# Graph network on one core: dense rounds on alternating PSUM banks, and two norms without a mean

**Trace summary.** The page is one execution under the profiler, slowest core; times in us unless marked ns, Lnnn a source line. Parts: engine busy times, 40 slices in busy tenths (PEclk is TensorE's granted clock), DMA queues, the critical chain, the costliest instruction groups (busy, mean ns, idle before and its releaser), DMA issues.

```text
span 2411.1 us, 11874 instructions
## 1 busy us (share of the span) xinstructions
PE 814.4 (34%) x2563; PEld 407.9 (17%) x2563; DVE 1424.4 (59%) x1928; ACT 327.4 (14%) x428; POOL 1383.5 (57%) x1261
## 2 busy tenths in 40 slices
PE   9657888701000530000017777750000890000000
PEld 2123444301000210000003333320000660000000
DVE  9955666578120349944979999999507425384000
ACT  0055444410000001200020000001100230000000
POOL 7877777788677710773037775000870058437776
PEclk9879999955555765555555555555555895555555
DMA  3285333331000010101021221001001010100000
GB/s 99 73 341 169 104 108 104 95 136 54 1 14 2 13 57 34 27 11 59 0 77 40 44 47 41 19 8 54 10 13 55 34 30 7 61 16 24 25 24 19
DMA packets 74625, 129.55 MB, mean 54 GB/s; under 512 B 32541, under 2 KB 57758, under 8 KB 72166
## 3 DMA queue, kind: packets, MB, share of 16 engines
q1 hardware_dynamic: 24214, 69.63, 7.6%
q0 software_dynamic: 40064, 18.67, 5.4%
q10 hardware_dynamic: 10320, 40.98, 4.7%
HBM read 61.47 MB, written 57.58 MB: 49 GB/s over the span
## 4 chain that ended last, share of the span: by engine, by line
POOL 32%; DVE 29%; issue 16%; PE 11%; DMA 6%; ACT 5%; DVEq 1%; SPq 0%; POOLq 0%; ACTq 0%; PEldq 0%
POOL bufG L648 8%; POOL out L626 7%; POOL landing L653 6%; POOL cand_feeders L648 4%; PE ps L730 4%; DVE bufB L1924 3%; DVE bufB L1317 2%; DVE bufN L1936 2%; DVE bufA L1297 2%; DVE stats L1273 1%; POOL xd L636 1%; PE ps L781 1%; POOL messages L653 1%; DVE bufN L1266 1%; PE ps L788 1%
## 5 line engine op out<-in xcount | busy, mean ns | idle before, releaser
L648 POOL DMA_INDIRECT bufG<-edge_table,x_src_i x138 | 183.8, 1332 | 455.5 <-DMA edge_table<-xd 288.5
L881 PE MATMUL ps<-w2c_sb,bufN 65*128 65x384 f32 x392 | 266.3, 864 | 166.7 <-DVEq L1935 81.7
L614 POOL DMA_INDIRECT ring_rows<-edge_table,ring_idx x196 | 190.4, 972 | 190.5 <-DMA ring_idx<-src_slot_i 129.6
L626 POOL DMA_INDIRECT out<-ring_rows,ring_idx x196 | 198.6, 1013 | 119.0 <-DMA ring_rows<-xd 61.0
L636 POOL DMA_INDIRECT xd<-in_x,dst_i x196 | 222.2, 1134 | 65.4 <-issue 62.9
L614 POOL DMA_INDIRECT ring_rows<-node_records,ring_idx x196 | 202.5, 1033 | 61.4 <-issue 61.4
L881 PEld LDWEIGHTS ps<-w2c_sb,bufN 65*128 65x128 f32 x392 | 124.6, 331 | 307.3 <-issue 194.6
L653 POOL DMA_INDIRECT landing<-bufG,x_own_i x138 | 150.1, 1088 | 42.1 <-issue 42.1
L798 PE MATMUL ps<-bufB,link_f 128*128 128x32 f32 x10 | 3.2, 412 | 446.1 <-DVE bufB L1317 446.1
L1402 DVE TENSOR_TENSOR xs<-xs,bufG 128x1344 f32<-128x1344 f32 (+1 forms) x15 | 22.0, 1465 | 222.6 <-DMA bufG<-landing 222.2
L1035 ACT ACTIVATE bufA<-xd 128x1344 f32<-128x1344 f32 (+1 forms) x20 | 25.0, 1248 | 786.1 <-DVE xd L1339 786.1
(11 more groups left out here) (436 smaller groups left out, 2226.6 us busy)
## 6 DMA issues: line engine op xcount, KB each, us to landing
bufB<-in_x ACTq DMA_DIRECT2D x27, 512.0 KB, 3.4
out<-bufB ACTq DMA_DIRECT2D x25, 512.0 KB, 3.0
edge_table<-xd SPq DMA_DIRECT2D x12, 672.0 KB, 3.0
bufG<-landing SPq DMA_DIRECT2D x12, 672.0 KB, 6.0
node_records<-bufA SPq DMA_DIRECT2D x4, 1700.0 KB, 6.9
node_records<-bufG SPq DMA_DIRECT2D x4, 1700.0 KB, 10.1
bufN<-in_wt_cols ACTq DMA_DIRECT2D x30, 224.0 KB, 3.5
bufG<-in_x SPq DMA_DIRECT2D x4, 1600.0 KB, 11.6
```

What stands on the lines that cost most here:

```text
L614: pool.indirect_dma_start(ring_rows[:, h, c * width:(c + 1) * width], None, table, bass.IndirectOffsetOnAxis(ap=ring_idx[:, h, c:c + 1], a ...
L626: pool.indirect_dma_start(table, bass.IndirectOffsetOnAxis(ap=ring_idx[:, h, c:c + 1], axis=0), ring_rows[:, h, c * width:(c + 1) * width] ...
L648: pool.indirect_dma_start(dest(c), None, table, bass.IndirectOffsetOnAxis(ap=idx[:, c:c + 1], axis=0)).then_inc(landed, 16)
L881: mm(ps[:, k % 6, 0:R_DIM], hid[s][:, c * P:(c + 1) * P], w2c_sb[:], start=True, stop=True).then_inc(r_ready, 1)
```

**Starting point.**

| what | value |
|---|---|
| median of the timed runs | 2422.08 us |
| the profiled execution | 2412.87 us, span 2411.1 us |
| VectorE busy | 1424.4 us (59%) |
| GpSimd busy | 1383.5 us (57%) |
| TensorE busy | 814.4 us (34%) |
| ScalarE busy | 327.4 us (14%) |
| chain that ended last | GpSimd 32%, VectorE 29%, issue 16%, TensorE 11%, DMA 6%, ScalarE 5% |

**Computes.**

```python
edge_index = jnp.stack([src, dst])
x = _layernorm(x + _L0_gnn_ref(x, src, dst))          # 10 propagation steps
x = _layernorm(x + _L1_gnn_ref(x, attn_w, src, dst))  # attention: softmax over incoming edges
x = _layernorm(x + _L2_gnn_ref(x, edge_weight, edge_attr_3, edge_index, ...))  # convolution by edge
x = _layernorm(x + _L3_gnn_ref(x, edge_index, W1, b1, W2, b2))  # two graph convolutions with self-loops
```

**Modification.** In the dense rounds the sum of round i goes to banks 4 and 5 or 6 and 7 by the parity of i; both halves of the hidden units go through banks 2 and 3, one after the other. The transposes back, the square and the last norm of round i-1 are done within round i. The identity's product is gone: VectorE copies the sum out of PSUM, adding bias and input in the same operation, where ScalarE made the copy with the bias before. In `layer_norm` a flag leaves out the reduce, the scaling and the subtraction of the mean; it is set for the norm behind the attention layer and for the last norm, where the centred W2 and bias now also serve the edges' convolution.

```diff
@@ -761,36 +761,48 @@
                                               dy[u][:, b * P:(b + 1) * P], id_sb[:])
                 ins.then_inc(d_turned, 1)
 
+
+
+            def dense_back(i, u):
+                pe.wait_ge(d_st, i + 1)
+                for b in range(DW // P):
+                    ins = nc.tensor.transpose(ps[:, 4 + 2 * u + b // 4, (b % 4) * P:(b % 4 + 1) * P],
+                                              dst_t[:, b * P:(b + 1) * P], id_sb[:])
+                ins.then_inc(d_back, 1)
+
             def dense_graph(i, u, first, ahead):
 
+                def hidden(a, ready):
+                    for half in range(2):
+                        ins = mm(ps[:, 2 + half, :], gw1_sb[:, a * P:(a + 1) * P],
+                                 dyt[u][:, half * 512:(half + 1) * 512], start=True, stop=True)
+                    ins.then_inc(ready, 1)
+
                 pe.wait_ge(d_yt, i + 1)
-                for a in range(2):
-                    for half in range(2):
-                        ins = mm(ps[:, 2 + 2 * a + half, :], gw1_sb[:, a * P:(a + 1) * P],
-                                 dyt[u][:, half * 512:(half + 1) * 512], start=True, stop=True)
-                ins.then_inc(d_hid, 1)
+                if not first:
+                    pe.wait_ge(d_relu_v, i)
+                hidden(0, d_hid)
+                if not first:
+                    dense_back(i - 1, 1 - u)
                 if ahead:
                     dense_turn(i + 1, 1 - u)
 
                 pe.wait_ge(d_relu_a, i + 1)
-                pe.wait_ge(d_relu_v, i + 1)
-                if not first:
-                    pe.wait_ge(d_done, i)
+                hidden(1, d_hid1)
+                if not isinstance(i, int) or i >= 2:
+                    pe.wait_ge(d_done, i - 1)
                 for half in range(2):
                     cols = slice(half * 512, (half + 1) * 512)
-                    mm(ps[:, 6 + half, :], id_sb[:], dyt[u][:, cols], start=True, stop=False)
-                    mm(ps[:, 6 + half, :], gw2c_sb[:, 0, :], dh0[:, cols], start=False, stop=False)
-                    ins = mm(ps[:, 6 + half, :], gw2c_sb[:, 1, :], dh1[:, cols], start=False, stop=True)
+                    mm(ps[:, 4 + 2 * u + half, :], gw2c_sb[:, 0, :], dh0[:, cols], start=True, stop=False)
+                pe.wait_ge(d_relu_v, i + 1)
+                for half in range(2):
+                    cols = slice(half * 512, (half + 1) * 512)
+                    ins = mm(ps[:, 4 + 2 * u + half, :], gw2c_sb[:, 1, :], dh1[:, cols], start=False, stop=True)
                 ins.then_inc(d_sum, 1)
-
-                pe.wait_ge(d_st, i + 1)
-                for b in range(DW // P):
-                    ins = nc.tensor.transpose(ps[:, 6 + b // 4, (b % 4) * P:(b % 4 + 1) * P],
-                                              dst_t[:, b * P:(b + 1) * P], id_sb[:])
-                ins.then_inc(d_back, 1)
 
             dense_turn(0, 0)
             dense_rounds(pe, dense_graph)
+            dense_back(ROUNDS - 1, 0)
 
             def hand_on(width, lhs=link_f, tail=None):
@@ -913,7 +925,7 @@
                     for s in range(2):
                         hs = bufB[:, (1 + s) * 7 * P + c * P:(1 + s) * 7 * P + (c + 1) * P]
                         ins = mm(ps[:, 6 + c // 4, (c % 4) * P + s * HID:(c % 4) * P + (s + 1) * HID], hs,
-                                 gw2_sb[:, s, s * HID:(s + 1) * HID], start=True, stop=True)
+                                 gw2c_sb[:, s, s * HID:(s + 1) * HID], start=True, stop=True)
                 ins.then_inc(m_o, 1)
 
             M = T // 28
@@ -977,31 +989,38 @@
                 act_e.wait_ge(d_turned, j + 1)
                 A(dyt[u], flat2(ps[:, 0:2, :]), ACT.Copy).then_inc(d_yt, 1)
 
+            def dense_finish(i, u):
+                act_e.wait_ge(d_back, i + 1)
+                A(dsq4, flat2(ps[:, 4 + 2 * u:6 + 2 * u, :]), ACT.Square).then_inc(d_sq4, 1)
+
             def dense_act(i, u, first, ahead):
                 act_e.wait_ge(d_hid, i + 1)
                 A(dh0, flat2(ps[:, 2:4, :]), ACT.Relu, bias=gb1_sb[:, 0:1]).then_inc(d_relu_a, 1)
+                if not first:
+                    dense_finish(i - 1, 1 - u)
                 if ahead:
+                    if not first:
+                        act_e.wait_ge(d_st, i)
                     dense_copy(i + 1, 1 - u)
                 if not first:
-                    act_e.wait_ge(d_done, i)
-                    act_e.dma_start(chunk(o_c, i - 1), do[1 - u]).then_inc(d_out[1 - u], 16)
+                    dense_rstd(i - 1, 2, d_var4, d_ln4, d_rstd4, 1.0 / D, epsc)
                 if ahead == 2:
                     dense_square(i + 2, u)
                     dense_rstd(i + 2, 1, d_var, d_ln, d_rstd, three, eps3c)
-                act_e.wait_ge(d_sum, i + 1)
-                A(dst_t, flat2(ps[:, 6:8, :]), ACT.Identity, bias=gb2c_col[:, 0:1]).then_inc(d_st, 1)
-                act_e.wait_ge(d_back, i + 1)
-                A(dsq4, flat2(ps[:, 6:8, :]), ACT.Square).then_inc(d_sq4, 1)
-                dense_rstd(i, 2, d_var4, d_ln4, d_rstd4, 1.0 / D, epsc)
-
+                if not isinstance(i, int) or i >= 2:
+                    act_e.wait_ge(d_done, i - 1)
+                    act_e.dma_start(chunk(o_c, i - 2), do[u]).then_inc(d_out[u], 16)
             for j in range(2):
                 dense_square(j, j)
                 dense_rstd(j, 1, d_var, d_ln, d_rstd, three, eps3c)
                 node_record(2 + j)
             dense_copy(0, 0)
             dense_rounds(act_e, dense_act, lambda i: (node_record(4 + i), node_record(7) if i == 2 else None))
-            act_e.wait_ge(d_done, ROUNDS)
-            act_e.dma_start(o_c[ROUNDS - 1], do[0]).then_inc(d_out[0], 16)
+            dense_finish(ROUNDS - 1, 0)
+            dense_rstd(ROUNDS - 1, 2, d_var4, d_ln4, d_rstd4, 1.0 / D, epsc)
+            for k in (2, 1):
+                act_e.wait_ge(d_done, ROUNDS + 1 - k)
+                act_e.dma_start(o_c[ROUNDS - k], do[k - 1]).then_inc(d_out[k - 1], 16)
             for u in range(2):
 
                 act_e.wait_ge(d_in[u], 16 * ((ROUNDS + 1 - u) // 2 + 1))
@@ -1223,6 +1242,7 @@
             for q in range(NQ):
                 link(V.tensor_scalar(gb2c_row[:, q, :], gb2_row[:], colmax[:, 0:1], None, ALU.subtract))
 
+            link(V.tensor_copy(gb2_row[:], gb2c_row[:, 0, :]))
             link(V.tensor_tensor(gb2c_row[:], gb2c_row[:], id_sb[:].rearrange("p (q d) -> p q d", d=D), ALU.mult))
             link(V.tensor_reduce(gb2c_col[:], gb2c_row[:].rearrange("p q d -> p (q d)"), AX.X, ALU.add))
 
@@ -1261,16 +1281,13 @@
                 dve.wait_ge(d_rstd, j + 1)
                 V.tensor_tensor(by_node(dy[u]), by_node(dy[u]), over(1), ALU.mult).then_inc(d_y, 1)
 
-            def dense_dve(i, u, first, ahead):
-                dve.wait_ge(d_hid, i + 1)
-                V.tensor_scalar(dh1, ps[:, 4:6, :].rearrange("p a b -> p (a b)"), gb1_sb[:, 0:1], 0.0,
-                                ALU.add, ALU.max).then_inc(d_relu_v, 1)
-                if ahead == 2:
-                    dense_center(i + 2, u)
-                    dense_variance(i + 2)
-                    dense_scale(i + 2, u)
+            def dense_variance4(i):
                 dve.wait_ge(d_sq4, i + 1)
+                if not isinstance(i, int) or i >= 1:
+                    dve.wait_ge(d_done, i)
                 V.tensor_reduce(stats[:, 2, :], by_node(dsq4), AX.X, ALU.add).then_inc(d_var4, 1)
+
+            def dense_out(i, u):
                 dve.wait_ge(d_rstd4, i + 1)
                 if isinstance(i, int):
                     if i >= 2:
@@ -1278,14 +1295,34 @@
                 else:
 
                     dve.wait_ge(d_out[u], 8 * (i - u))
-                V.tensor_tensor(by_node(do[u]), ps[:, 6:8, :].rearrange("p a (n d) -> p (a n) d", d=D), over(2),
-                                ALU.mult).then_inc(d_done, 1)
+                V.tensor_tensor(by_node(do[u]), ps[:, 4 + 2 * u:6 + 2 * u, :].rearrange("p a (n d) -> p (a n) d", d=D),
+                                over(2), ALU.mult).then_inc(d_done, 1)
+
+            def dense_dve(i, u, first, ahead):
+                dve.wait_ge(d_hid, i + 1)
+                if ahead == 2:
+                    dense_center(i + 2, u)
+                if not first:
+                    dense_variance4(i - 1)
+                dve.wait_ge(d_hid1, i + 1)
+                V.tensor_scalar(dh1, ps[:, 2:4, :].rearrange("p a b -> p (a b)"), gb1_sb[:, 0:1], 0.0,
+                                ALU.add, ALU.max).then_inc(d_relu_v, 1)
+                if not first:
+                    dense_out(i - 1, 1 - u)
+                if ahead == 2:
+                    dense_variance(i + 2)
+                    dense_scale(i + 2, u)
+                dve.wait_ge(d_sum, i + 1)
+                V.scalar_tensor_tensor(out=dst_t, in0=ps[:, 4 + 2 * u:6 + 2 * u, :].rearrange("p a b -> p (a b)"),
```

(17 more changed lines are left out.)

**Outcome.** Faster: a run takes 1.6% less time than it did.

The kernel after takes 2382.12 us, the median of 4 runs (2379.87 to 2384.78), against 2422.23 us before (4 runs by then): 40.1 us less, a ratio of 0.9837 with a 95% interval of 0.982 to 0.9854.

A forecast was written before the change was run, and what follows sets the result against it. The prediction took GpSimd's gather queue, not the dense rounds, to bound that part, with both norms on the path. Its terms 3.6 + 14.4 + 3.4 gave 21.4 us less, so 2401 us, between 2391 and 2411.

The forecast's parts named there:

- That GpSimd and not the rounds bounds this stage: Dense rounds: they end at 490.95 us, but VectorE's later work waits for the feeders' fetch in GpSimd's gather queue.
- the 3.58 us of GpSimd's idle time: GpSimd's idle time before the fetch of 64 feeder columns; shorter rounds win at most this on the path.
- The norms: Attention layer's norm 14.4 us shorter (15.9 less about 1.5 of waiting); last norm's first part 3.4 us shorter.
- The strongest way to end slower: Nine VectorE operations chain with TensorE's and ScalarE's answers; round over 15.5 us, time about 2455 us; chance of slower 0.03.
- about 2 were forecast: Dense rounds of about 13.4 us: each should get shorter by about 2 us.

**Why the prediction was wrong: right bound, but its length was taken as fixed.**

**The main cause of the 40 us.** The two norms give 21.3 us (measured with them alone, 2420.5 to 2399.2 us) and the dense rounds 20.5 us (with them alone, 2420.5 to 2400.0 us). The dense gain does not come from shorter rounds as such: with every round 1.3 us longer the time was the same. It comes from GpSimd's row of indirect gathers, which runs beside the rounds and sets when the next stage can go on: VectorE now holds these gathers up less. In the traces of these two runs the gathers of the node records take 10.5 us less, 8.9 us of it in the gathers themselves, and the stretch from there to the end of the feeders' fetch takes 7.6 us less, 6.3 us of it in one gather beside a memset.

**That GpSimd and not the rounds bounds this stage: right.** With VectorE's relu done twice in every round, the rounds ended 31 us later and the kernel took 2379.9 us, no more than the kernel after (2382.1). With an operation of the round left out, the rounds ended 18.5 us earlier and the kernel took 6.1 us more.

**That the dense part is therefore worth at most the 3.58 us of GpSimd's idle time: the step that failed.** The prediction took the time of a gather as fixed and only the idle time as something to be won. But in the kernel before every round cost the gathers about 0.9 us: the centring and the scaling, VectorE's two operations of 1.23 us whose inputs both lie in SBUF, were running when a gather began, which then took 1.15 to 1.5 us instead of 0.94. Over the gathers of the node records that is 17.6 us; after the change it is 7.9 us, less than 0.5 a round, with the same two operations in a round. The hint was on the page before: 1033 ns as the mean of these gathers, where most of them take 945, which is 17 us over 196. The Trainium skill, page "SBUF — State Buffer", section "Who interferes with whom", says that a VectorE instruction with two SBUF inputs contends with a GpSimd instruction that reads SBUF; the traces agree, since in all seven every gather of the node records that took over 1.0 us began during the centring or the scaling and ended 0.81 to 0.82 us after it, and none that began during another operation of the round took over 0.96.

**Why the same operations hold less.** They hold by phase. GpSimd starts a gather every 1.25 us if nothing stops it, and an operation that holds one each round sets the gathers to the same place in the next: after the change the gathers behind the scaling start 10.5 us apart. A round of 10.48 us is 8 gathers and holds of 0.39 and 0.09 us; one of 11.80 us (VectorE's relu done twice) is 9 and holds of 0.47 and 0.09; one of 9.57 us (without the scaling) is 7 and a hold of 0.83; two rounds of before, 26.78 us, were 20 gathers and four holds of 1.8 us together. That is how leaving out the scaling made the kernel 6.1 us slower: a gather came to begin right behind the start of the centring, and in its trace the gathers of the node records lost 13.1 instead of 7.9 us; the 5.2 us between them are most of the difference. That the change landed on a good phase is luck as far as these runs show, and nothing that the diff aims at.

**The part behind the ring gather.** VectorE's memset of 5.29 us is the first operation behind the rounds. In the kernel before it fell among the gathers of the destination rows, and one of these lasted 6.82 us (7.27 with the norms alone); now that the rounds end at 412 us it falls among the gathers of the node records and holds none. With the memset alone put back among the destination gathers the kernel took 2388.2 us, 6.1 us more. So the rounds' earlier end did pay, but through this and not through the idle 3.58 us: in the run with the norms alone, with the rounds of before, that idle time was 0.30 us, and the long gather was there all the same.

**The norms: the mechanism right, one term missing.** The attention layer's norm went from 30.58 to 16.38 us, 14.2 us (14.4 forecast), and the way to the scatter got 3.35 us shorter (3.4 forecast). The scatter itself was left out of the sum: with the norms alone it takes 257.0 instead of 259.4 us. In the two kernels with the mean, three of its writes begin during the mean's subtraction of a later part, an operation with both inputs in SBUF, and take 1.82 instead of 0.97 us, 2.6 us together; in the five traces without it that operation is gone and no write takes 1.82 us. No run changed the subtractions beside the scatter alone.

**The strongest way to end slower did not come about.** VectorE's nine operations did not chain with the answers of the other engines: the round took 10.48 us, not over 15.5. That is 2.9 us less than before, where about 2 were forecast.

**What the trace before hid.** The profiled execution of before was 9.4 us faster than the timed median. Its first 134 gathers took 201.6 us; in the six other traces they took 204.7 to 209.9, 209.2 with the same rounds. Whoever subtracts the two traces finds 28.5 us instead of 40.

**What to carry to other kernels.**

Where GpSimd's indirect gathers bound a stage, look for VectorE's operations that are running when a gather begins that lasts longer than the rest, and count the excess over the shortest gather: that is what can be won or lost there, by the round's length as much as by its content. A change to an engine that has slack can then pay or cost by moving its long operations among the gathers, so the gain of one operation less is not even sure in sign (here 0.9 us less per round cost 6.1 us). And compare the profiled execution's time with the timed ones before subtracting traces.

**What the runs showed of the hardware that was not expected.**

- A memset of 128 x 6272 float32 held an indirect gather for its whole length in three kernels (gathers of 6.82, 7.27 and 6.47 us), when it fell among the gathers of destination rows; in four others, the kernel after among them, where it fell among the gathers of node records, the gathers stayed at 0.94 to 0.95 us. The Trainium skill, page "SBUF — State Buffer", section "Who interferes with whom", says that an instruction with at most one SBUF input outside the two-port modes does not contend. If the memset runs outside these modes, which no run here shows, that fits only the second case; the measurement decides. Why the kind or the moment of the gather makes the difference stays open; each held gather began 0.25 to 1.04 us ahead of the memset.
- While VectorE counts degrees, a gather takes either about 0.95 us or steadily 1.53 us, and the change from the one to the other came at 13 to 20 us in six executions and at 36 us in one. What brings it about is not known.
